# The tail of the graph attention layer by row tile, one score table, and 48 dummy matmuls while the last scores are put

### What is the reference?

```python
# layer 1; x is 384 x 1024, duplicates among the edges count each
x = x * rsqrt(mean(x**2) + EPS) * rms_w
x = x @ W_down                                # 384 x 256
xl, xr = (x @ Wl).reshape(n, 4, 64), (x @ Wr).reshape(n, 4, 64)
msg = xl[src] + xr[dst]                       # per edge, self loops added
act = where(msg > 0, msg, 0.2 * msg)
e = einsum('ehd,hd->eh', act, att)            # 4 scores an edge
m = segment_max(e, dst)
p = exp(e - m[dst])
alpha = p / (segment_sum(p, dst)[dst] + 1e-16)
out = segment_sum(alpha * xl[src], dst)       # 384 x 256
x = layernorm(x + out @ W_up)                 # 384 x 1024
```

### What does the change do?

There is one score table. A duplicate of a pair is left out of the puts if one of the 256 edges before its tile holds it already, or a later one of its own tile; for this, the number of earlier occurrences is counted on VectorE, 51 operations of 128x256, in the K and Q stages of layer 0, on rows of keys that SyncE loads. Three puts are in flight. The counts go into the exponent as their logarithm. The tail runs by tile of 128 destination nodes: the transposes of a tile, its weighting with the turned weights as the stationary operand and 64 moving columns, the scaling of the result by the inverse sum, two transposes of it, and its up projection. TensorE gets 48 matmuls of 260 columns whose result nobody reads, behind a wait for the 45th put.

```diff
-PIECES = [(0, slice(0, N * H1 // 2)), (0, slice(N * H1 // 2, N * H1)), (1, slice(0, N * H1)), (2, slice(0, N * H1))]
+FLIGHT = 3
+WARM_PUTS = 15
+WARM = 48
+WINDOW = (FLIGHT - 1) * P
...
-        tab_score = [nc.dram_tensor(f"tab_score{i}", [NN + P, H1], F32, kind="Internal").ap() for i in range(2)]
+        tab_score = nc.dram_tensor("tab_score", [NN + FLIGHT * P, H1], F32, kind="Internal").ap()
+        tab_key = nc.dram_tensor("tab_key", [WINDOW + E], F32, kind="Internal").ap()
...
+                if 0 <= (j := g - K0 - 9) < EG:
+                    if j == 0:
+                        eng.wait_ge(key_stored, 32)
+                        eng.wait_ge(same_ready, EG)
+                        eng.wait_ge(idx_ready, EG)
+                    if j >= 2:
+                        eng.wait_ge(window_done, j - 1)
+                    eng.dma_start(key_rows[:, j % 2, :], tab_key[GT * P * j:GT * P * (j + 1) + WINDOW].partition_broadcast(P)) \
+                       .then_inc(key_rows_loaded[j % 2], 16)
...
-            for i in range(2):
-                eng.wait_ge(score_put[i], 16 * ((ET + 1 - i) // 2))
+            for i in range(FLIGHT):
+                eng.wait_ge(score_put[i], 16 * (ET // FLIGHT))
             eng.wait_ge(msg_done, GT * (EG + 1))
-            for r, half in PIECES:
-                for sc, tab in zip((sc0, sc1), tab_score):
-                    rows_r = tab[r * P * N:(r + 1) * P * N, :].rearrange("(p s) h -> p (s h)", p=P)
-                    eng.dma_start(sc[:, r, half], rows_r[:, half]).then_inc(scores_loaded[PIECES.index((r, half))], 16)
+            for r in range(NT):
+                eng.dma_start(sc0[:, r, :], tab_score[r * P * N:(r + 1) * P * N, :].rearrange("(p s) h -> p (s h)", p=P)) \
+                   .then_inc(scores_loaded[r], 16)
             for r in range(NT - 1):
...
-                if t >= 2:
-                    eng.wait_ge(score_put[t % 2], 16 * (t // 2))
-                eng.indirect_dma_start(tab_score[t % 2], bass.IndirectOffsetOnAxis(ap=idx1[:, t:t + 1].bitcast(U32), axis=0),
-                                       score_e[:, NT + t, :], None).then_inc(score_put[t % 2], 16)
+                if t >= FLIGHT:
+                    eng.wait_ge(score_put[t % FLIGHT], 16 * (t // FLIGHT))
+                eng.indirect_dma_start(tab_score, bass.IndirectOffsetOnAxis(ap=idx2[:, t:t + 1].bitcast(U32), axis=0),
+                                       score_e[:, NT + t, :], None).then_inc(score_put[t % FLIGHT], 16)
 
...
+            eng.wait_ge(count_floor, 1)
+            eng.activation(count[:], count[:], ACT.Ln).then_inc(log_count_ready, 1)
+
             def exponential1(r):
 
-                eng.wait_ge(max1_ready, r + 1)
                 for h in range(H1):
-                    eng.activation(p1[:, r, h, :], sc0[:, r, :].rearrange("p (s h) -> p h s", h=H1)[:, h, :], ACT.Exp,
-                                   bias=m1[:, r, 1, h:h + 1]).then_inc(exp1_done, 1)
...
-                    eng.activation(o2_hi[rows(k), k // 2, :], bank[6 + k % 2][rows(k), 0:N], ACT.Copy).then_inc(o2_hi_ready, 1)
+                    eng.wait_ge(max1_ready, H1 * r + h + 1)
+                    eng.activation(p1[:, r, h, :], p1[:, r, h, :], ACT.Exp, scale=-1.0, bias=neg_max1[:, r, h:h + 1],
+                                   accum_out=sum1[:, r, h:h + 1]).then_inc(exp1_done, 1)
+
+            def prob1_hi(r):
+
+                if r >= 2:
+                    eng.wait_ge(av1_done, r - 1)
+                for i in range(NT):
+                    eng.wait_ge(t1_done, NT * r + i + 1)
+                    eng.activation(at_hi[:, r % 2, i, :], bank[i], ACT.Copy).then_inc(at_hi_ready, 1)
+
+            def out1_hi(r):
+
+                eng.wait_ge(o2_turned, r + 1)
+                eng.activation(o2_hi[:, r % 2, :, :], bank[3 + 3 * (r % 2)][:, HID:2 * HID].rearrange("p (f n) -> p f n", f=2),
+                               ACT.Copy).then_inc(o2_hi_ready, 1)
+
+            def deviation(r):
+
+                eng.wait_ge(var_ready, NT + r + 1)
+                eng.activation(st1[:, r, 2:3], st1[:, r, 0:1], ACT.Sqrt).then_inc(std_ready, 1)
+
             def norm2(r):
 
                 eng.wait_ge(norm_ready, r + 1)
                 eng.activation(xn[:, r, :], xn[:, r, :], ACT.Identity, scale=st1[:, r, 4:5], bias=st1[:, r, 5:6]) \
                    .then_inc(x2_ready, 1)
 
-            for r in range(NT):
-                eng.wait_ge(var_ready, NT + r + 1)
-                eng.activation(st1[:, r, 2:3], st1[:, r, 0:1], ACT.Sqrt).then_inc(std_ready, 1)
-                if r < NT - 1:
-                    norm2(r)
+            exponential1(0)
+            prob1_hi(0)
+            exponential1(1)
+            exponential1(2)
+            prob1_hi(1)
+            out1_hi(0)
+            prob1_hi(2)
+            deviation(0)
+            out1_hi(1)
+            norm2(0)
+            out1_hi(2)
+            deviation(1)
+            norm2(1)
+            deviation(2)
...
+            def window(j):
+
+                if not 0 <= j < EG:
+                    return
+                eng.wait_ge(key_rows_loaded[j % 2], 16 * (j // 2 + 1))
+                if j:
+                    eng.wait_ge(window_done, j)
+                for i in range(GT):
+                    t = GT * j + i
+                    ins = eng.tensor_scalar(key_hits[:, i, :], key_rows[:, j % 2, i * P:i * P + WINDOW], key0[:, t:t + 1], 0.0,
+                                            ALU.is_equal, ALU.add, accum_out=earlier[:, t:t + 1])
+                ins.then_inc(window_done, 1)
+
+            def score_index():
+
+                eng.wait_ge(window_done, EG)
+                for i in range(FLIGHT):
+                    eng.tensor_scalar(gap2[:, i:ET:FLIGHT], key1[:, i:ET:FLIGHT], dump_row[:, 0:1], float(P * i),
+                                      ALU.subtract, ALU.subtract)
+                link(eng.scalar_tensor_tensor(out=fresh[:], in0=earlier[:], scalar=0.0, in1=keep[:], op0=ALU.is_equal,
+                                              op1=ALU.mult))
+                link(eng.tensor_tensor(gap2[:], gap2[:], fresh[:], ALU.mult))
+                for i in range(FLIGHT):
+                    ins = eng.tensor_scalar(idx2[:, i:ET:FLIGHT], gap2[:, i:ET:FLIGHT], dump_row[:, 0:1], float(P * i),
+                                            ALU.add, ALU.add)
+                ins.then_inc(idx2_ready, 1)
...
+            eng.wait_ge(count_ready, 16)
+            eng.tensor_scalar(count[:], count[:], 1.0, None, ALU.max).then_inc(count_floor, 1)
...
             def maxima1(r):
 
-                pieces = [(i, half) for i, (tile, half) in enumerate(PIECES) if tile == r]
-                for n, (i, half) in enumerate(pieces):
...
-                                      o2_hi[rows(k), k // 2, :].bitcast(F32), ALU.subtract).then_inc(o2_lo_ready, 1)
+                eng.wait_ge(scores_loaded[r], 16)
+                if r == 0:
+                    eng.wait_ge(log_count_ready, 1)
+                for h in range(H1):
+                    eng.tensor_tensor_reduce(p1[:, r, h, :], sc0[:, r, :].rearrange("p (s h) -> p h s", h=H1)[:, h, :],
+                                             count[:, r, :], -1.0, -FAR, ALU.add, ALU.min,
+                                             neg_max1[:, r, h:h + 1]).then_inc(max1_ready, 1)
+
+            def prob1_lo(r):
+
+                for i in range(NT):
+                    eng.wait_ge(at_hi_ready, NT * r + i + 1)
+                    eng.tensor_tensor(at_lo[:, r % 2, i, :], bank[i], at_hi[:, r % 2, i, :].bitcast(F32),
+                                      ALU.subtract).then_inc(at_lo_ready, 1)
+
+            def weighted1(r):
+
+                eng.wait_ge(exp1_done, H1 * (r + 1))
+                link(eng.tensor_scalar(sum1[:, r, :], sum1[:, r, :], EPS_DEN, None, ALU.add))
+                link(eng.reciprocal(inv_sum1[:, r, :], sum1[:, r, :]))
+                eng.wait_ge(av1_done, r + 1)
+                eng.tensor_tensor(o2[:, r % 2, :].rearrange("p (h d) -> p h d", h=H1),
+                                  bank[3 + 3 * (r % 2)][:, 0:HID].rearrange("p (h d) -> p h d", h=H1),
+                                  inv_sum1[:, r, :].unsqueeze(2).to_broadcast([P, H1, D1]), ALU.mult).then_inc(o2_ready, 1)
+
+            def out1_lo(r):
+
+                eng.wait_ge(o2_hi_ready, r + 1)
+                eng.tensor_tensor(o2_lo[:, r % 2, :, :], bank[3 + 3 * (r % 2)][:, HID:2 * HID].rearrange("p (f n) -> p f n", f=2),
+                                  o2_hi[:, r % 2, :, :].bitcast(F32), ALU.subtract).then_inc(o2_lo_ready, 1)
+
+            def residual1(r):
+
+                residual(r, up_done, 4 + 2 * (r % 2))
+                eng.tensor_scalar(st1[:, r, 0:1], mv[:, r, 1:2], EPS_LN, None, ALU.add).then_inc(var_ready, 1)
...
+            maxima1(0)
+            maxima1(1)
+            prob1_lo(0)
+            maxima1(2)
+            weighted1(0)
+            prob1_lo(1)
+            out1_lo(0)
+            prob1_lo(2)
```

(167 more changed lines are left out.)

57 lines of the change are left out of this document (11 added, 46 removed).

### What does the profiler show before the change?

One profiled execution on the slowest core, in us unless ns is written; L12 is line 12 of the kernel. 1 busy time (PEld: TensorE's weight loads), 2 busy tenths in 40 slices (PEclk: granted clock), 3 DMA queues, 4 the chain that ended last, 5 costly groups with the idle time before them and its releaser, 6 DMA issues.

```text
span 502.9 us, 7503 instructions
## 1 busy us (share of the span) xinstructions
PE 434.8 (86%) x2604; PEld 408.0 (81%) x2604; DVE 358.8 (71%) x773; ACT 257.0 (51%) x568; POOL 211.9 (42%) x180
## 2 busy tenths in 40 slices
PE   3899999999999999999999999978899999200384
PEld 3899888999999999899999888867899999200383
DVE  3797668786444468988888884677677777648757
ACT  4654444454333334666667664224566665307842
POOL 6110115566542353777788861000066777700000
PEclk9999999999999999999999999999899999755598
DMA  8799963333333397332223327970000000072003
GB/s 272 285 266 175 411 258 125 111 122 132 121 127 130 129 295 194 85 42 29 31 32 41 43 42 191 385 313 1 0 3 1 2 2 2 1 280 96 1 1 125
DMA packets 26895, 61.63 MB, mean 123 GB/s; under 512 B 13168, under 2 KB 14576, under 8 KB 26352
## 3 DMA queue, kind: packets, MB, share of 16 engines
q1 hardware_dynamic: 14416, 54.78, 31.1%
q0 software_dynamic: 12448, 6.46, 9.2%
HBM read 51.81 MB, written 9.40 MB: 122 GB/s over the span
## 4 chain that ended last, share of the span: by engine, by line
PE 67%; DVE 10%; POOL 8%; issue 5%; ACT 4%; DMA 4%; SPq 1%; DVEq 0%; POOLq 0%; ACTq 0%
PE psum L1058 19%; PE psum L1060 19%; PE psum L1059 19%; POOL tab_score L487 8%; PE psum L1173 3%; PE psum L1094 2%; DMA w_raw<-in_w_stream 2%; PE psum L1270 2%; PE psum L1271 2%; ACT p L661 1%; PE psum L1300 1%; DMA sc<-tab_score 1%; DVE m L994 1%; DVE stats L896 1%; DVE xn L895 1%
## 5 line engine op out<-in xcount | busy, mean ns | idle before, releaser
L471 POOL DMA_INDIRECT tab_count<-same,idx x51 | 86.0, 1686 | 34.0 <-DMA tab_count<-same,idx 22.1
L453 POOL DMA_INDIRECT tab_mask<-wedge,idx x51 | 54.3, 1065 | 95.1 <-DMA tab_mask<-wedge,idx 50.9
L487 POOL DMA_INDIRECT tab_score<-score_e,idx x51 | 53.6, 1051 | 80.6 <-DVE score_e L967 60.9
L714 DVE TENSOR_TENSOR w_lo<-w_raw,w_hi 128x1024 fp32r<-128x1024 f32 x55 | 67.7, 1233 | 22.1 <-ACT w_hi L499 21.6
L1058 PE MATMUL psum<-xT_hi,w_hi 128*128 128x384 f32 x192 | 66.7, 348 | 9.7 <-DVE w_lo L755 6.6
L1270 PE MATMUL psum<-lr_hi,onehot 128*128 128x260 f32 x306 | 73.6, 284 | 0.0
L1271 PE MATMUL psum<-lr_lo,onehot 128*128 128x260 f32 x306 | 73.5, 283 | 0.0
L1059 PE MATMUL psum<-xT_lo,w_hi 128*128 128x384 f32 x192 | 65.5, 341 | 0.0
L1060 PE MATMUL psum<-xT_hi,w_lo 128*128 128x384 f32 x192 | 65.5, 341 | 0.0
L499 ACT ACTIVATE w_hi<-w_raw 128x1024 fp32r<-128x1024 f32 x55 | 57.7, 1052 | 11.3 <-DMA w_raw<-in_w_stream 9.3
L1270 PEld LDWEIGHTS psum<-lr_hi,onehot 128*128 128x128 f32 x306 | 58.1, 190 | 0.0
(11 more groups left out here) (199 smaller groups left out, 1068.7 us busy)
## 6 DMA issues: line engine op xcount, KB each, us to landing
w_raw<-in_w_stream SPq DMA_DIRECT2D x60, 512.0 KB, 3.6
tab_score<-far SPq DMA_DIRECT2D x2, 2304.0 KB, 16.6
src_row<-in_srcL SPq DMA_DIRECT2D x1, 3264.0 KB, 13.6
dst_row<-in_dstL SPq DMA_DIRECT2D x1, 3264.0 KB, 20.8
sc<-tab_score SPq DMA_DIRECT2D x4, 768.0 KB, 9.8
xT_raw<-in_xT SPq DMA_DIRECT2D x4, 384.0 KB, 5.3
xn<-in_x SPq DMA_DIRECT2D x1, 1536.0 KB, 17.7
xn<-in_bo POOLq DMA_DIRECT2D x3, 512.0 KB, 14.7
```

The source lines that it names most:

```text
L453: eng.indirect_dma_start(tab_mask[i], bass.IndirectOffsetOnAxis(ap=idx0[:, t:t + 1].bitcast(U32), axis=0), wedge[:, t:t + 1], None).then_i ...
L471: eng.indirect_dma_start(tab_count[t % 2], bass.IndirectOffsetOnAxis(ap=idx1[:, t:t + 1].bitcast(U32), axis=0), same[:, t:t + 1], None, co ...
L487: eng.indirect_dma_start(tab_score[t % 2], bass.IndirectOffsetOnAxis(ap=idx1[:, t:t + 1].bitcast(U32), axis=0), score_e[:, NT + t, :], Non ...
L714: eng.tensor_tensor(w_slot(w_lo, wo_lo, down_lo, g), w_raw[:, g % RAW, :], w_slot(w_hi, wo_hi, down_hi, g).bitcast(F32), ALU.subtract).the ...
```

### What were the times without the change?

| what | value |
|---|---|
| time, median of 3 runs | 504.94 us (503.81 to 505.56) |
| the profiled execution | 504.84 us, span 502.9 us |
| busy share of the span | TensorE 86%, VectorE 71%, ScalarE 51%, GpSimd 42% |
| chain that ended last, by line | puts of scores (line 487) 8% of the span, loads of scores 1% |
| 51 puts of scores | first starts at 366.3 us, last at 440.0, 972 ns median |
| last VectorE row statistics | 498.4 us |

### What was expected?

The bound was taken as a chain: GpSimd's score puts until 440 us, then a 61 us tail. Tail steps from 446 us summed to about 494.5, plus 2 us between span and time: 496 us, range 489.5 to 502.5.

### Did it help?

New time over old: 1.025, so slower.

The changed kernel took 517.92 us (median of 4 runs, 513.65 to 519.34) against 504.53 us before on the same chip: a ratio of 1.025, 95% interval 1.0186 to 1.0313. It is slower, where 496 us was forecast.

A forecast was written before the change was run, and what follows sets the result against it.

The forecast's parts named there:

- the price of finding the duplicates: Layer 0's K and Q stages: 51 window counts on VectorE, in stages that TensorE fills, taken as 0 to 1.5 us.
- the clock: Tail: low level when scores arrive, rising after several busy us; narrow products and transposes 0.21 us low, about half that high.
- the low level when the scores arrive: Start of the tail: TensorE's level falls some 3 us after it stops, so the clock is low when scores arrive.
- The 51 puts are paced by GpSimd's issue: Score puts: GpSimd's own issue paces them, so three in flight on one table should not shorten them.
- The log count with the maximum: Tail: one strided operation costing about 0.8 us a head, 3.3 us a tile.
- the narrow matmul at the low level: Tail: 36 narrow products and 12 transposes at 0.21 us each at the low clock.
- The first transpose: Start of the tail's TensorE work: began at 473.0 us before, could now begin near 448.
- the dummies: Unread TensorE matmuls before the tail: 5.7 us at the high clock, covering 433 to about 440 us.
- TensorE idles for much of the tail: Part behind the score puts: 61 of the 503 us, during most of which TensorE idles.
- the two windows cited for it: Profile rows of the kernel before, cited as [rows 3] for TensorE idling during most of the 61 us tail.
- The way to the slower side that was named: Tail: 108 weight loads with 64 columns, low clock throughout, 0.4 us each; 20 us more, about 512 us; slower overall 0.09.

### Why was the prediction wrong?

**The main cause of the measured outcome: the new loads of key rows made the masks of layer 0 late.** The changed kernel loads 17 broadcasts of 320 KB between 107 and 180 us, to find duplicate edges. In that time GpSimd writes layer 0's mask with small puts, each waiting until the one before it in its table has landed. With the DMA share at 0.69 instead of 0.43, the last of these puts started at 186.0 us instead of 169.8. VectorE waited 12.9 us for the masks, TensorE 11.4 us for VectorE's evacuation, and everything behind came 14.9 us later. The changed kernel with 2 of its 17 loads showed no difference from the kernel before (ratio 1.0008, 0.9932 to 1.0085); with all loads but none of the new counts on VectorE it stayed slower (1.0133, 1.0066 to 1.0200), with a wait of 10.1 us for the masks. Such loads added to the unchanged kernel cost 17.5 us as 34 loads (ratio 1.0356), with a wait of 22.9 us against 3.6 without them. As 17 loads they cost 3.3 us (ratio 1.0069), but its trace waits 3.2 us for the masks, no more than one of the kernel before.

The chain itself shows it too. Its 20th put starts before the first of the loads is issued (107.3 to 109.7 us), so what the loads do to it lies between that put and the last:

| traced execution | 20th mask put starts | from there to the last put |
|---|---|---|
| kernel before | 103.2 and 102.5 us | 66.6 and 70.7 us |
| changed kernel with 2 of the 17 loads | 107.3 | 71.1 |
| kernel before with 17 loads | 102.6 | 73.0 |
| changed kernel | 106.6 and 102.1 | 79.4 and 76.5 |
| the same with 256 columns in the weighting | 103.2 | 75.2 |
| the same without the counts | 103.7 | 78.4 |
| kernel before with 34 loads | 108.9 | 89.9 |

So of the 16.2 us by which the last put was late in the first trace of the changed kernel, 12.8 lie where the loads run, and 3.4 were there ahead of them.

**The step that failed: the price of finding the duplicates.** The prediction priced it as 51 counts on VectorE beside a full TensorE, 0 to 1.5 us, and left it out of the sum that gave 496 us. For VectorE that was right: TensorE was full from 107 to 184 us with the counts there. In the run it stood for 14.9 us ahead of the first score put (with the 3.4 us of the chain's lateness that the loads don't explain). It looked at the engine and not at the transfers that feed it. The trace of before had the warning: the last 5 mask puts each waited some 3 us for the landing of the one before, and VectorE took up the masks at 184.6 us, when their last load had been issued at 175.2 and such loads landed in 8.0 us (median).

The Trainium skill, "DMA: Bandwidth & Descriptors", section "Queues, rings and completion order", says that each DMA engine takes turns between the queues that have work for it, a packet at a time. By that rule a small put stands behind packets of a large load on another queue. The traces agree as far as they go: with 34 added loads the puts of that stretch landed 4.7 us (median, at most 7.1) behind their issue, against 3.9 us (at most 4.1) in the first trace of the kernel before. The 17 loads of the changed kernel didn't move this median (3.9 us, at most 5.3); what grew was the number and length of the waits, from 27.8 us in 12 to 39.0 us in 14 between 107 and 184 us. No trace shows packets of one queue behind those of another, so that part of the mechanism stays argued.

**The term of the tail that was mis-sized: the clock.** The prediction let the stretch behind the last put shrink by 8.4 us, with the low level when the scores arrive, its rise during the first tile's transposes and weighting, and the high level from there. It shrank by 1.3. TensorE was at 1.2 GHz from 470 to 486 us and again from 494 to 503: in the weighting, matmuls with 64 columns behind a weight load lost the level even back to back, going from 0.111 to 0.213 us each at 493.5 us without a gap. With 256 columns behind each load (which spoils the result), and nothing else changed, the level stayed at 1.00 through the weighting of tiles 1 and 2, and the stretch took 54.8 us: 8.1 us less than before, about the 8.4 forecast. The 64 columns cost 6.8 us. Three more traces with 64 columns have 61.9, 62.2 and 62.6 us there, a second one with 256 has 54.7. In all four with 64 columns the level falls in the middle of the weighting of tiles 1 and 2 (at 486.1 to 493.5 us), in the two with 256 it doesn't. The two terms together are the whole miss: 14.9 us ahead of the first score put and 7.1 in the tail, where the forecast ended at 494.5 us of span and the measured one at 516.4.

The Trainium skill, "TensorE: Matmul & The Clock Gate", section "Part 1: The HAM clock gate", says that the slow state is the default and that "activity releases the throttle". The fall in the idle time behind the dummies agrees. That matmuls can run without a gap and still lose the level is not in that sentence; the trace decides.

**What was right.** The 51 puts are paced by GpSimd's issue: three in flight on one table took 73.6 us, two tables with one put in flight on each 73.7. The log count with the maximum cost 0.77 us a head in the chain (forecast 0.8), and the narrow matmul at the low level 0.213 us (forecast 0.21). The first transpose began 8.1 us behind the last put's start, as forecast. The low level when the scores arrive came out too: the dummies ran from 447.1 to 453.1 us, the level fell at about 456, and the first transpose came at 462.9. So the dummies bought no high level for the transposes; no run leaves them out to show what else they do. That TensorE idles for much of the tail was right, though the two windows cited for it don't show it: in the kernel before it waited 42.5 us for the first transpose.

**The way to the slower side that was named** had the low level throughout and 0.4 us for each narrow matmul, 20 us more, for 512 us (496 and 20 are 516). The mechanism was half right: the low level did hold for much of the tail. But a narrow matmul cost 0.213 us there, half of what was said, and the slower side was reached by a way that wasn't named.

**How large the loss is** depends on the execution and the chip: 1.025 on one chip and 1.0101 on another, with intervals that don't meet, and the wait for the masks 12.9 and 7.0 us. The chain of small puts moves from run to run in the kernel before too (its last put at 169.8 and 173.2 us in two traces). Part of the difference is there before any load: against the first trace of the kernel before, the 20th put was 3.4 us late in the first trace of the changed kernel and 1.1 us early in the second. From that put on the chain took 12.8 and 9.8 us longer. Why by more on one chip is open. The same reading accounts for the one trace of the changed kernel with only 2 of its loads, which still waited 6.2 us for the masks (DMA share 0.42 from 107 to 184 us, as before): its 20th put came 4.1 us late, ahead of the loads, and from there its chain took 71.1 us, about the 70.7 of the kernel before. Why a chain is late by its 20th put is open.

### What carries over to other kernels?

That the engine which reads a new transfer has time to spare doesn't make the transfer free: look what else waits for a DMA in the same stretch, above all a serial chain of small ones, and how long before its use the chain ends. Work that moves out of the tail lands in some other stretch, and is priced by what is tightest there. When a product is turned around so that the large operand becomes the stationary one, count the columns that move behind each weight load: at nearly the same price for one matmul, 256 columns kept the clock up in the weighting here and 64 lost it.

### What did the runs show of the hardware that was not expected?

Matmuls of 64 columns, each with its weight load, follow each other every 0.111 us at the high level, those of 256 every 0.12: four times the columns for nearly nothing. The narrow ones lost the level while back to back; the wide ones started at the low level at 462.8 us, and the level rose at 467.0 while they ran.

Twice the added traffic cost about five times the time: 17 loads added to the kernel before 3.3 us (ratio 1.0013 to 1.0126), 34 loads 17.5 us (1.0257 to 1.0456).

Loads added to the kernel before also slowed TensorE's matmuls: 438 instead of 446 from 107 to 184 us at a granted clock of 1.00, with 17 loads as with 34. The loads of the changed kernel, of the same size, didn't (446). The cause is open.
